# Windowed attention: the transposed values of a row made by 16 small products into two score banks

**Trace summary.** The page is one execution under the profiler, slowest core; times in us unless marked ns, Lnnn a source line. Parts: engine busy times, 40 slices in busy tenths (PEclk is TensorE's granted clock), DMA queues, the critical chain, the costliest instruction groups (busy, mean ns, idle before and its releaser), DMA issues. The chain is left out here.

```text
span 2025.5 us, 43463 instructions
## 1 busy us (share of the span) xinstructions
PE 1657.3 (82%) x15300; PEld 658.1 (32%) x15300; DVE 1350.7 (67%) x1920; ACT 1358.4 (67%) x2705; POOL 1163.7 (57%) x1334
## 2 busy tenths in 40 slices
PE   6699997868999969867777777667775695899999
PEld 2255554215555522312222222122221221233333
DVE  4588885237888832689999999999999315112111
ACT  6588886665888865876676777666763677454554
POOL 4756663245667540589999999999998404000000
PEclk9899998998999989977677667766665898899999
DMA  2000000000000000455665566556652000000000
GB/s 76 4 6 8 6 5 2 1 3 2 8 5 8 3 1 0 100 128 122 138 137 116 122 137 136 117 122 138 136 117 57 21 0 1 5 13 13 9 13 17
DMA packets 58825, 103.97 MB, mean 51 GB/s; under 512 B 18496, under 2 KB 37504, under 8 KB 58496
## 3 DMA queue, kind: packets, MB, share of 16 engines
q1 hardware_dynamic: 58624, 101.32, 22.1%
HBM read 84.26 MB, written 17.03 MB: 50 GB/s over the span
## 5 line engine op out<-in xcount | busy, mean ns | idle before, releaser
L1450 POOL TENSOR_TENSOR mb_hc<-mb_hst,mb_crep 128x396 f32<-128x396 f32 x512 | 516.2, 1026 | 40.5 <-DVE mb_hst L1406 35.5
L1406 DVE TENSOR_TENSOR_SCAN mb_hst<-mb_da,mb_carry,mb_dr 128x396 f32<-128x396 f32 x448 | 472.0, 1054 | 0.0
L1270 ACT ACTIVATE mb_da<-mb_rep,a_t 128x396 f32<-128x396 f32 x512 | 304.7, 619 | 153.5 <-DVE mb_hst L1406 146.5
L1392 DVE TENSOR_TENSOR mb_dr<-mb_rep,mb_brep 128x396 f32<-128x396 f32 x512 | 294.2, 575 | 5.8 <-issue 5.8
L1220 PE MATMUL mb_ysum<-mb_hc,pack_mamba 128*32 128x396 f32 x1024 | 161.1, 713 | 109.8 <-POOL mb_hc L1450 109.3
L1636 ACT ACTIVATE me_hid<-me_ps,pack_moe 128x396 f32<-128x396 f32 x256 | 137.3, 587 | 141.1 <-PE me_ps L1584 141.1
L463 POOL TENSOR_TENSOR at_km<-at_kf,pack_base 128x784 f32<-128x784 f32 x128 | 192.6, 1516 | 44.0 <-ACT at_kf L708 42.7
L1208 PE MATMUL mb_brep<-mb_bc,pack_mamba 32*128 32x396 f32 x256 | 157.4, 704 | 30.6 <-DVE mb_dr L1392 30.0
L870 DVE TENSOR_TENSOR at_scores<-at_scores,bias 128x784 f32<-128x784 f32 x128 | 125.5, 981 | 78.5 <-PE at_scores L558 76.0
L738 ACT ACTIVATE at_pt<-at_tp 98x512 f32<-98x512 f32 x256 | 137.6, 589 | 28.4 <-PE at_tp L570 28.3
L882 DVE TENSOR_TENSOR at_e<-at_scores,at_mx 128x784 f32<-128x784 f32 x128 | 124.8, 975 | 10.1
(11 more groups left out here) (196 smaller groups left out, 3143.4 us busy)
## 6 DMA issues: line engine op xcount, KB each, us to landing
mb_rep<-dt_rows SPq DMA_DIRECT2D x128, 396.0 KB, 6.4
mb_crep<-c_rows SPq DMA_DIRECT2D x128, 198.0 KB, 8.4
dt_rows<-mb_dtu SPq DMA_DIRECT2D x32, 396.0 KB, 2.4
out_dram<-me_tok SPq DMA_DIRECT2D x32, 99.0 KB
tx_w<-txt_w_dram SPq DMA_DIRECT2D x12, 129.0 KB, 2.1
pack_swin<-swin_dram SPq DMA_DIRECT2D x2, 649.5 KB, 5.6
pack_mamba<-mamba_dram SPq DMA_DIRECT2D x1, 1040.5 KB, 8.3
pack_moe<-moe_dram SPq DMA_DIRECT2D x1, 977.0 KB, 4.6
```

The source lines that it names most:

```text
L1270: act.activation(da[:, g % DAB, :], rep[:, k % 2, w % 4, 0, :], ACT.Exp, scale=p["A"][:, w:w + 1]).then_inc(decay, 1)
L1392: dve.tensor_tensor(dr[g % DRB][:, :CH], rep[:, k % 2, w % 4, 1, :], brep[g4 % 2][:, :CH], ALU.mult).then_inc(driven, 1)
L1406: dve.tensor_tensor_scan(hst[:, g % HSB, :], da[:, g % DAB, :], dr[g % DRB][:, :CH], before, ALU.mult, ALU.add).then_inc(scanned, 1)
L1450: pool.tensor_tensor(hc[:, g % HCB, :], hst[:, g % HSB, :], crep[:, k % 2, w // 4, :], ALU.mult).then_inc(hc_done, 1)
```

**Starting point.**

- Median of three runs: 2030.83 us (2030.12 to 2031.13)
- Profiled execution: 2027.31 us, span 2025.5 us
- TensorE busy, 600 to 650 us (attention of the second block): 47.66 of 50 us, granted clock 1.00
- VectorE busy there: 40.82 us
- ScalarE busy there: 40.65 us
- GpSimd busy there: 33.30 us
- VectorE, a quarter: bias (L870), maximum (L878), subtraction (L882): 981, 971, 975 ns
- VectorE, division (L890), 190 to 296 us: 357 ns
- ScalarE, copy of a bank of transposed probabilities (L738): 589 ns

**Computes.**

```python
xw = _window_partition(h)                       # (windows, 49, 64)
qkv = (xw @ p['qkv_w'].T + p['qkv_b']).reshape(B_, N, 3, NH, HD).transpose(2, 0, 3, 1, 4)
q, k, v = (qkv[0], qkv[1], qkv[2])
attn = jnp.einsum('bhnd,bhmd->bhnm', q * SCALE, k)
attn = attn + p['rpb'][rpi].transpose(2, 0, 1)[None]      # and a mask in the shifted block
attn = jax.nn.softmax(attn, axis=-1)
o = jnp.einsum('bhnm,bhmd->bhnd', attn, v).transpose(0, 2, 1, 3).reshape(B_, N, C)
o = o @ p['proj_w'].T + p['proj_b']
```

**Modification.** The transposed values of a row are made in one go in quarter 1, by 16 products of 64 channels (8 windows, two halves of the partitions), each half into a bank of its own of the score pair that quarters 0 and 2 use. VectorE copies one bank and ScalarE the other. The products wait for VectorE to be done with quarter 0's scores, and the scores of quarter 2 wait for both copies. TensorE's order in quarter 1 becomes: transposes, value products, text product, values of two quarters ago, scores of quarter 2. The bank `gp` is no longer used for the values, GpSimd stages the next row in quarter 2 instead of 1, and the waits on `gp` name other signals.

```diff
@@ -391,6 +391,13 @@
         op = core.ps(ctx, f"at{blk}_op", [P, 512])
         gp = core.ps(ctx, f"at{blk}_gp", [P, 512])
 
+        def value_slots(j, half, odd):
+            to = slice(16 + odd * HD, 16 + odd * HD + HD)
+            return vb[:, j, :, :].rearrange("p w (h d) -> p w h d", d=32)[:, :, 4 * half:4 * half + 4, to]
+
+        def value_rows(half, odd):
+            return scores[0:2 * WN, 0, half, :].rearrange("p (w h d) -> p w h d", w=NW, d=2 * HD)[:, :, :, odd * HD:odd * HD + HD]
+
         def schedule(emit_prep, emit_slot, finish, eng, unrolled=False):
 
             emit_prep(0)
@@ -441,7 +448,7 @@
             @block.gpsimd
             def _(pool):
                 def stage(k, j, c):
-                    pool.wait_ge(vt_mm, CREDIT + 2 * (BC + c + 1 - 2))
+                    pool.wait_ge(vt_mm, CREDIT + BC + c + 1 - 2)
                     for part in window_parts(shifted, j, k):
                         for twin in range(2):
                             last = pool.tensor_copy(window_view(xw[:, j, :], part, twin), image_view(xn, j, part))
@@ -499,10 +506,10 @@
                         mask_heads(1 - j, c + 1, q - 1)
                     if q == 3 and not is_first(c):
                         residual(k - (1 - j), (j + 1) % 2, c - 1)
-                    if q == 1 and not (isinstance(k, int) and k == NW - 1):
-                        stage(k + 1, j, c + 2)
                     if q == 2:
                         text_steps(k, 4 * j + 2)
+                    if q == 2 and not (isinstance(k, int) and k == NW - 1):
+                        stage(k + 1, j, c + 2)
 
                 def finish():
                     residual(NW - 1, 1, NCH - 1)
@@ -525,25 +532,24 @@
 
                 def k_product(j, c):
                     pe.wait_ge(staged, CREDIT + BC + c + 1)
-                    pe.wait_ge(vt_out, CREDIT + 2 * (BC + c))
+                    if c in (1, 2):
+                        pe.wait_ge(q_out, CREDIT + BC + c)
+                    elif c > 2:
+                        pe.wait_ge(proj_out, CREDIT + BC + c - 2)
                     pe.matmul(gp[:, :ROW], p["wk"], one_of_twins(j), start=True, stop=True).then_inc(k_mm, 1)
 
                 def q_product(j, c):
                     pe.wait_ge(k_out, CREDIT + BC + c + 1)
                     pe.matmul(gp[:, :ROW], p["wq"], one_of_twins(j), start=True, stop=True).then_inc(q_mm, 1)
 
-                def v_products(j, c, half_row, before):
-                    if half_row:
-                        pe.wait_ge(vt_out, CREDIT + 2 * (BC + c) + 1)
-                    elif before is not None:
-                        pe.wait_ge(proj_out, CREDIT + BC + before + 1)
-                    else:
-                        pe.wait_ge(q_out, CREDIT + BC + c + 1)
-                    for w in range(4):
-                        win = 4 * half_row + w
-                        m = pe.matmul(gp[0:2 * WN, w * P:(w + 1) * P],
-                                      xw[:, j, win * 2 * WN:(win + 1) * 2 * WN], p["wv"],
-                                      start=True, stop=True)
+                def v_products(j, c):
+                    pe.wait_ge(centred, CREDIT + BQ + 4 * c + 1)
+                    for win in range(NW):
+                        for half in range(2):
+                            rows = slice(64 * half, 64 * half + 64)
+                            m = pe.matmul(scores[0:2 * WN, 0, half, win * C:win * C + C],
+                                          xw[rows, j, win * 2 * WN:(win + 1) * 2 * WN], p["wv"][rows, rows],
+                                          start=True, stop=True)
                     m.then_inc(vt_mm, 1)
 
                 def score(j, c, q):
@@ -551,6 +557,8 @@
                     pe.wait_ge(q_out, CREDIT + BC + c + 1)
                     pe.wait_ge(k_masked, CREDIT + BQ + g + 1)
                     pe.wait_ge(centred, CREDIT + BQ + g + 1 - 2)
+                    if q == 2:
+                        pe.wait_ge(vt_out, CREDIT + 2 * (BC + c + 1))
                     for w in range(2):
                         first = (2 * q + w) * WN
                         for half in range(2):
@@ -617,7 +625,7 @@
                     if q_row is not None:
                         pe.wait_ge(q_out, CREDIT + BC + q_row + 1)
                     else:
-                        pe.wait_ge(vt_out, CREDIT + 2 * (BC + NCH))
+                        pe.wait_ge(proj_out, CREDIT + BC + NCH - 2)
                     for half in range(2):
                         m = pe.matmul(gp[64 - 64 * half:128 - 64 * half, :ROW], p["wo"][:, half, :], oc[:, :],
                                       start=True, stop=True)
@@ -655,8 +663,6 @@
                     pe.wait_ge(zeroed, CREDIT + 2 * (blk + 1))
                     k_product(0, 0)
                     q_product(0, 0)
-                    v_products(0, 0, 0, None)
-                    v_products(0, 0, 1, None)
                     score(0, 0, 0)
 
                 def slot(k, j, c, q):
@@ -666,24 +672,24 @@
                     ahead = not is_last(c)
                     if behind:
                         transposes(cb, qb)
-                    if q == 0 and not is_first(c):
-                        v_products(j, c, 1, None)
+                    if q == 1:
+                        v_products(j, c)
                     if q == 2 and ahead:
                         text_read(k, 4 * j + 2)
                         q_product(1 - j, c + 1)
                     if q == 3 and not is_first(c):
                         text_read(k, 4 * j + 3)
                         projection(c - 1, c + 1 if ahead else None)
+                    if q == 1:
+                        text_steps(k, 4 * j + 1, c)
+                    if q == 1 and behind:
+                        values(jb, cb, qb)
                     if q < 3:
                         score(j, c, q + 1)
                     elif ahead:
                         score(1 - j, c + 1, 0)
-                    if q == 1:
-                        text_steps(k, 4 * j + 1, c)
-                    if behind:
+                    if q != 1 and behind:
                         values(jb, cb, qb)
-                    if q == 3 and ahead:
-                        v_products(1 - j, c + 1, 0, None if is_first(c) else c - 1)
                     if q == 0 and ahead:
                         k_product(1 - j, c + 1)
                     if q == 2:
@@ -713,17 +719,13 @@
                     act.activation(qf[:, j, 0:ROW], gp[:, :ROW], ACT.Identity, scale=HD ** -0.5,
                                    bias=p["bq_scaled"][:, :]).then_inc(q_out, 1)
 
-                def vt_copy(j, c, half_row):
-
-                    act.wait_ge(vt_mm, CREDIT + 2 * (BC + c) + half_row + 1)
+                def vt_copy(j, c):
+
+                    act.wait_ge(vt_mm, CREDIT + BC + c + 1)
                     act.wait_ge(pv_mm, CREDIT + 8 * (BC + c - 1))
                     for odd in range(2):
-                        d = slice(odd * HD, odd * HD + HD)
-                        to = slice(16 + odd * HD, 16 + odd * HD + HD)
-                        m = act.activation(vb[:, j, 4 * half_row:4 * half_row + 4, :]
-                                           .rearrange("p w (h d) -> p w h d", d=32)[:, :, :, to],
-                                           gp[0:2 * WN, :].rearrange("p (w h d) -> p w h d", w=4, d=2 * HD)[:, :, :, d],
-                                           ACT.Copy, scale=core.paritymask[:, odd * HD:odd * HD + 1])
+                        m = act.activation(value_slots(j, 1, odd), value_rows(1, odd), ACT.Copy,
+                                           scale=core.paritymask[:, odd * HD:odd * HD + 1])
                     m.then_inc(vt_out, 1)
 
                 def exponential(c, q):
@@ -812,8 +814,6 @@
                     act.wait_ge(zeroed, CREDIT + 2 * (blk + 1))
                     k_copy(0, 0)
                     q_copies(0, 0)
-                    vt_copy(0, 0, 0)
-                    vt_copy(0, 0, 1)
 
                 def quarter_before(c, q):
                     return (c - 1, 3) if q == 0 else (c, q - 1)
@@ -829,8 +829,8 @@
                     if behind:
                         pt_copy(cb, qb, 0)
                         pt_copy(cb, qb, 1)
-                    if q == 0 and not is_first(c):
-                        vt_copy(j, c, 1)
+                    if q == 1:
+                        vt_copy(j, c)
                     if q == 2 and ahead:
                         q_copies(1 - j, c + 1)
                     if q == 3 and not is_first(c):
@@ -844,8 +844,6 @@
                         text_affine(k, 4 * j)
                     if q == 1:
                         text_from_bank(k, 4 * j + 1)
-                    if q == 3 and ahead:
-                        vt_copy(1 - j, c + 1, 0)
                     text_gates(k, 4 * j + q)
 
                 def finish():
@@ -883,6 +881,14 @@
                                       mx[:, q % 2, :].rearrange("p (w h) -> p w h", w=2).unsqueeze(3)
```

(8 more changed lines are left out.)

**After the run.** Run time went up by 1.6%.

The changed kernel took 2062.84 us (median of four, 2059.43 to 2064.37) against 2030.96 us: a ratio of 1.0156, 95% interval 1.0140 to 1.0172, or 32 us more. The forecast was 2057 us.

A forecast was written before the change was run, and what follows sets the result against it. The prediction took a loop of waits between TensorE and VectorE to bound the changed rows: about 1 us more in each of 32 rows (+32 us), less some 5 us from shorter starts, sum +27 us: 2057 us, range 2034 to 2074.

The forecast's parts named there:

- a loop of waits between TensorE and VectorE: Attention rows: VectorE's quarters and divisions alternate with TensorE's values, products, transposes and scores; 13.4 us before, 15.5 us after.
- TensorE's saved work doesn't show: Attention rows: by TensorE's work alone a row would fall from 15.1 to about 13.7 us, but the loop prevents it.
- The loop is 13.4 us without the insertion: Attention rows before the change: the waits between TensorE and VectorE add up to 13.4 us, hidden under 15.1 us.
- The place costs the time: Quarter 1: the new value products sit inside the loop of waits, bringing it from 13.4 to 15.5 us.
- What is inserted is products (1.2 us) plus values (0.92 us): Ahead of quarter 2's scores: value products 1.2 us and values of quarter 3 0.92 us enter the loop.
- VectorE's copies run beside these: Quarter 1: VectorE's copies of the value products run beside the inserted TensorE work; no time added for them.
- Sixteen products take 1.2 us: Value products of 64 columns in quarter 1: estimated 1.2 us, from sixteen transposes at 0.65 us with one record each.
- The two starts give back 5 us: Start of each block, now without value products: shorter, some 5 us given back for both blocks.
- Rows about 1 us longer: Attention rows: 15.5 to 16.4 us instead of 15.1 us, about 1 us more in each of 32 rows, +32 us.
- The strongest way to the other side, an overlap in the loop that lets TensorE's saved work show: Waits in the loop overlap more; TensorE's saved 1.4 us shows by half: 2010 us; chance of over 0.2% faster 0.14.

**Why the prediction was right.**

The forecast was 2057 us (2034 to 2074), slower; measured were 2062.84 us, 1.56% more than before. Main cause, shown: the value products, and what has to follow them before the scores of quarter 2, were put into a loop of waits between TensorE and VectorE. That loop was shorter than a row before and now sets the row: in a row without a text product the stretch of TensorE from the transposes of quarter 1 to the scores of quarter 2 took 0.76 us with the products nearly all out and 3.11 us in the changed kernel, the row 13.41 and 15.79 us, and the rest of the loop 12.65 and 12.68 us. Rows grew from 15.04 to 16.27 us, means of both blocks, or 39 us in 32 rows, and two shorter starts gave back 10 us.

- *TensorE's saved work doesn't show.* Right. Its busy time fell, from about 14.4 to 13.9 us a row, and the rows got longer; its waits for VectorE's division, 100 to 310 us, rose from 0.4 to 17.6 us. The saving that the forecast counted on, 1.4 us a row, was nearer 1.0 us, by estimate from starts (2 x 1.05 us and a wait of 0.43 us before, 1.49 us after).
- *The loop is 13.4 us without the insertion.* Near: with 14 of 16 products, the copies, their waits and the new order taken out, a row without a text product took 13.41 us and the kernel 1981 us. No other part of the change kept the rows longer than that. That the figures meet so closely is luck, since two products are still in: 12.65 us and the 0.59 us from transposes to scores with nothing between (259.46 to 260.05 in the timeline before) make 13.2 us, by estimate.
- *The place costs the time.* Shown for most of it: the same products and copies, with the products in quarter 0 ahead of the values that wait for the division, and with the scores of quarter 2 ahead of the values as before the change, gave 2034.5 us. Put back behind these values, the key product and the transposes, still with scores ahead of values, they cost 20 us more (2054.5 us). The rest doesn't go by the place alone: moved ahead, the rows still took 15.48 us, 0.44 us more than before the change. In a row without a text product the scores of quarter 2 waited 0.78 us for VectorE's copy there; no run takes that copy out.
- *What is inserted is products (1.2 us) plus values (0.92 us).* Incomplete in its parts, and somewhat short: the stretch grew from 0.59 us to 3.11 us, by 2.5 us and not by 2.1 us. Fourteen of the products cost 38 us (1981 to 2019 us, both without copies). Behind them the copies (0.84 and 0.88 us) and the values (0.92 us) lie side by side, and the copies alone fill the gap: with the scores put ahead of the values again, so that only copies stand before the scores, the stretch was 3.12 us and the kernel took 2054.5 us. The values alone would fill 0.91 of the 1.14 us from the end of the products to the scores, by estimate from their starts; no run leaves both copies out with the values ahead of the scores.
- *VectorE's copies run beside these.* Right to 0.2 us: leaving VectorE's copies out gave 2058.8 us, and VectorE's wait for scores, 100 to 310 us, grew from 24.2 to 45.6 us in their place. In a row without a text product the scores waited 0.16 us for VectorE's copy.
- *Sixteen products take 1.2 us.* Too small: 1.49 us from start to start. I sized them by the transposes, twice sixteen records of 64 columns. The mean weight load differs between the two; that it makes the difference is not shown. These groups, 190 to 296 us, are first of the kernel before, then of the kernel after:

```profile
L544 PEld LDWEIGHTS at_gp<-pack_swin,at_xw 128*98 128x98 f32 x112 | 12.6, 163 | 5.0 <-ACT at_vb L723 3.9
```

```profile
L578 PEld LDWEIGHTS at_tp<-pack_base,at_e 64*98 64x98 f32 x416 | 13.3, 124 | 10.9 <-ACT at_e L734 6.5 <-issue 3.4
...
L550 PEld LDWEIGHTS at_scores<-pack_swin,at_xw 64*98 64x98 f32 x192 | 8.8, 163 | 0.0
```

  A value product's load of 64 rows lasts as long as one of 128 rows (163 ns), a transpose's 124 ns, and there are 32 loads in a row of windows instead of 16.
- *The two starts give back 5 us.* Too small: 4.9 us each. The four-product halves take 2.03 us at the start of a block, not 1.12 us, since the granted clock there is 0.50 (the 1.2 GHz level, 77 to 88 us of the kernel before), after 8 us in which TensorE waited for the staging.
- *Rows about 1 us longer.* Measured 1.23 us. The forecast's own rows, 15.5 to 16.4 us (its parts add up to 16.3 us), have their middle 0.85 us above 15.1 us; it rounded that up to 1 us, and with 0.85 us its sum would have been 22 us. The errors of the rows and of the starts have opposite signs. So that 27 us met 32 us so closely is luck in part; the way and the mechanism are not.
- *The strongest way to the other side, an overlap in the loop that lets TensorE's saved work show.* It did not come about; the rest of the loop took 12.65 to 12.68 us in five kernels, whatever stood in the stretch.

The Trainium skill ("TensorE: Matmul & The Clock Gate", LDWEIGHTS) says that a weight load goes by its columns and not by the contract dimension; the 163 ns at 64 and at 128 rows agree. A transpose's load of as many columns (98) took 124 ns, so here the columns are not all that counts. "TensorEngine Tiling (Array Packing)" of the Trainium skill, PSUM Bottleneck, warns that tiling speeds up TensorE but not the evacuation of PSUM, and advises to share it between ScalarE and VectorE; here the products of a row went from 2 x 1.05 us (starts 253.68 to 254.73 and 255.81 to 256.86 in the timeline before) to 1.49 us, while copying half a row's values out of PSUM still took 0.84 us on ScalarE and takes 0.88 us on VectorE, beside each other; the trace agrees.

**What to carry to other kernels.**

Before work is moved to where an engine seems to have a buffer free, follow the waits round until they come back to the same instruction, and add the durations by starts, over all engines. In a row without a text product 2.5 us were put into the loop here and the row grew by 1.2 us (14.62 to 15.79 us): the rest fitted under the row as it was. A borrowed bank is paid for with everything between its last reader and its next writer, the products, the slower of the copies, and whatever the program order puts in between. Two things that fill the same gap can't be priced by taking one out: take out both, and then put each back.

**What the runs showed that I had not expected.**

- Two parts of one change hid one another: values ahead of the scores of quarter 2 cost 64 us by themselves (1981 to 2045 us), and on top of products and copies at most 8 us (2054.5 to 2062.8 us, where the intervals of the two ratios just overlap; by the rows of the traces it is 2 us). Alone, the order makes the scores wait for ScalarE's copy of the transposed probabilities and for the values (2.74 us from transposes to scores); in the changed kernel the products run during that wait.
- The loop left room below the kernel before: with the products nearly all out, rows took 13.7 us (215.4 / 15.75), and with all products in but no copies (scores ahead of values in both) the kernel was still 0.6% faster than before. There it is the copies and what waits for them that take the time from below the kernel before (2019 us) to above it (2054.5 us).
- Even with the products moved into quarter 0, where TensorE makes them beside VectorE's division, the change won nothing (2034.5 us against 2031 us): the rows stayed 0.44 us longer than before, and what the two shorter starts gave back hid most of it.
- Halving the rows of the stationary tile left the load at 163 ns, and sixteen products of 64 rows and 64 columns took 1.49 us, not half of the 2.10 us of eight products of 128 by 128.
